# Payload scattered as rows of 64 bytes into wider DRAM tables, and read back with a stride

### What is the reference?

```python
def _gat_conv(h, W_l, al, ar, b, src, dst, n):
    hp = h @ W_l
    el = hp @ al
    er = hp @ ar
    e = jax.nn.leaky_relu(el[src] + er[dst], NEG_SLOPE)
    emax = jax.ops.segment_max(e, dst, num_segments=n)
    ex = jnp.exp(e - emax[dst])
    denom = jax.ops.segment_sum(ex, dst, num_segments=n)
    alpha = ex / denom[dst]
    out = jax.ops.segment_sum(hp[src] * alpha[:, None], dst, num_segments=n)
    return out + b
```

### Which lines change?

A row of a payload table is now 16 words (64 bytes) instead of two. A scatter copies eight neighbouring edges' words of a partition for every row: the first two words are the edge's own, the other fourteen are whatever follows in SBUF and are never read. The payload tile is seven columns longer, so that the last rows have something to copy. The tables are eight times as large, and the padding fill writes all of them (18.4 MB instead of 2.3 MB, in the same pieces of 128 bytes). The load at the start of attention takes words 0 and 1 of every row. It was one DMA, in pieces of 32 bytes (four rows); it is now four DMAs, one for each k, in pieces of 8 bytes.

```diff
+WIDE = 8
@@ setup
-        self.pay = [None, kp("pay1", [P, ET, 2], I32), kp("pay2", [P, FT, 2], I32)]
+        self.pay = [None, kp("pay1", [P, ET + WIDE - 1, 2], I32), kp("pay2", [P, FT + WIDE - 1, 2], I32)]
...
-        self.pay_sorted = [None] + [nc.dram_tensor(f"pay_sorted{g}", (n * GE, 2), I32).ap() for g, n in ((1, NG0), (2, NG1))]
+        self.pay_sorted = [None] + [nc.dram_tensor(f"pay_sorted{g}", (n * GE, 2 * WIDE), I32).ap() for g, n in ((1, NG0), (2, NG1))]
...
+                for q, n in ((1, ET), (2, FT)):
+                    c(nc.vector.memset(self.pay[q][:, n:n + WIDE - 1, :], 0))
@@ sorts
-                        c(v.tensor_copy(self.pay[g][:, :, 1].bitcast(F32), m2))
+                        c(v.tensor_copy(self.pay[g][:, 0:cc, 1].bitcast(F32), m2))
...
-                        c(v.tensor_scalar(self.pay[g][:, :, 0], src, N - 1, None, ALU.min))
+                        c(v.tensor_scalar(self.pay[g][:, 0:cc, 0], src, N - 1, None, ALU.min))
@@ scatter_pool
-                in_=self.pay[g][:, lo + n, :], in_offset=None,
+                in_=self.pay[g][:, lo + n:lo + n + WIDE, :].rearrange("p a b -> p (a b)"), in_offset=None,
@@ attention
-            load_all(sp, [(pay[:, :, :, :].rearrange("p s k c -> p s (k c)"),
-                           self.pay_sorted[gi].rearrange("(s p k) c -> p s (k c)", p=P, k=K))], s_ld)
+            sorted_rows = self.pay_sorted[gi].rearrange("(s p k) c -> p s k c", p=P, k=K)
+            with nc.allow_non_contiguous_dma(reason="two words of each row"):
+                load_all(sp, [(pay[:, :, k, :], sorted_rows[:, :, k, 0:2]) for k in range(K)], s_ld)
...
-            pool.wait_ge(s_ld, 16)
+            pool.wait_ge(s_ld, 16 * K)
...
-            act.wait_ge(s_ld, 16)
+            act.wait_ge(s_ld, 16 * K)
...
-            dve.wait_ge(s_ld, 16)
+            dve.wait_ge(s_ld, 16 * K)
```

### Where does the old version spend its time?

How to read it: one execution, slowest core, us unless ns; L and a number is a source line. 1 busy time by engine, 2 the same in 40 slices (tenths; PEclk the granted TensorE clock), 3 DMA queues, 4 the chain that set the end, 5 groups by cost and what they waited for, 6 DMA issues and landing times. The chain is left out here.

```text
span 11271.6 us, 143716 instructions
## 1 busy us (share of the span) xinstructions
PE 6316.7 (56%) x35637; PEld 4056.4 (36%) x35637; DVE 5536.5 (49%) x18102; ACT 2944.4 (26%) x7323; POOL 6037.6 (54%) x5966
## 2 busy tenths in 40 slices
PE   0000012952211797376777357677327999998799
PEld 0000002921100454254544244454214444444466
DVE  8568001931000223366666456666516777777422
ACT  0000000410000122133333123333105666666311
POOL 3778675065777102466666466666655555555100
PEclk9999999965655898688888678888655555555799
DMA  4111100100000000233334243333302111134100
GB/s 111 24 23 21 22 3 9 45 5 1 21 1 1 0 0 5 53 91 90 90 90 88 35 86 90 90 90 90 40 4 13 10 10 10 10 10 10 20 0 23
DMA packets 478839, 404.06 MB, mean 36 GB/s; under 512 B 295745, under 2 KB 411192, under 8 KB 478520
## 3 DMA queue, kind: packets, MB, share of 16 engines
q0 software_dynamic: 223232, 306.44, 15.6%
q1 hardware_dynamic: 217656, 77.17, 3.6%
q10 hardware_dynamic: 37632, 17.48, 0.6%
HBM read 345.14 MB, written 55.70 MB: 36 GB/s over the span
## 5 line engine op out<-in xcount | busy, mean ns | idle before, releaser
L424 POOL DMA_INDIRECT pay_sorted<-pay,pos x1856 | 1890.1, 1018 | 1868.2 <-PEq L1086 694.0
L725 POOL DMA_INDIRECT G<-tab_gat,pay x2048 | 2042.4, 997 | 1221.2 <-issue 550.8
L725 POOL DMA_INDIRECT G<-tab_rt,pay x1216 | 1158.7, 953 | 953.8 <-PE pU L800 581.1
L759 PE MATMUL pW<-aT,sel 12*128 12x512 bf16 (+1 forms) x1728 | 954.7, 553 | 1038.1 <-ACT aT L818 682.8
L796 PE MATMUL pU<-G,PM 128*128 128x257 f32 x4096 | 1321.2, 478 | 3.9 <-DVE acc L1044 3.9
L260 POOL DMA_INDIRECT attr_sorted<-rows,pos x832 | 944.8, 1136 | 412.5 <-issue 253.4
L1548 DVE TENSOR_TENSOR t<-pO,BL 128x1024 f32<-128x1024 f32 (+1 forms) x130 | 151.2, 1163 | 1898.7 <-PE pO L1495 1008.4
L796 PEld LDWEIGHTS pU<-G,PM 128*128 128x128 f32 x4096 | 918.8, 236 | 229.0 <-issue 33.5
L761 PE MATMUL pW<-low,Nm 128*128 128x128 bf16 x6912 | 964.8, 288 | 0.0
L1495 PE MATMUL pO<-WL,H 128*128 128x256 f32 x2744 | 637.3, 389 | 565.8 <-issue 347.7
L947 DVE TENSOR_TENSOR_SCAN running<-pW,half 128x256 f32<-128x256 f32 x1216 | 767.9, 677 | 363.0 <-ACT half L839 277.6
(11 more groups left out here) (273 smaller groups left out, 11157.4 us busy)
## 6 DMA issues: line engine op xcount, KB each, us to landing
G<-tab_gat,pay POOLq DMA_INDIRECT x2048
pay_sorted<-pay,pos POOLq DMA_INDIRECT x1856
G<-tab_rt,pay POOLq DMA_INDIRECT x1216
attr_sorted<-zattr SPq DMA_DIRECT2D x1, 16896.0 KB
rows<-attr_sorted ACTq DMA_DIRECT2D x256, 66.0 KB
attr_sorted<-rows,pos POOLq DMA_INDIRECT x832
rows<-in_edge_attr_dram SPq DMA_DIRECT2D x51, 256.0 KB
tab_gat<-rows SPq DMA_DIRECT2D x24, 518.0 KB
```

The costliest lines, as they stand in the source:

```text
L424: pool.indirect_dma_start(out=out, out_offset=bass.IndirectOffsetOnAxis(ap=self.pos[g][:, lo + n:lo + n + 1], axis=0), in_=self.pay[g][:, ...
L725: pool.indirect_dma_start(out=G[:, j, k, :], out_offset=None, in_=table, in_offset=bass.IndirectOffsetOnAxis(ap=pay[:, g, k, 0:1], axis=0))\
L759: nc.tensor.matmul(w[:, :], sel[:, h, :], aT[:, j % 2, :], start=True, stop=False)
```

### What were the times without the change?

| what | value |
|---|---|
| time, median of 3 runs | 11345.83 us (11326.6 to 11352.92) |
| the profiled execution's own time | 11273.76 us |
| its span in the profile | 11271.6 us |
| granted TensorE clock, mean | 0.769 of full speed |
| TensorE matmul (PE) busy | 6316.7 us, 56% |
| VectorE (DVE) busy | 5536.5 us, 49% |
| ScalarE (ACT) busy | 2944.4 us, 26% |
| GpSimd (POOL) busy | 6037.6 us, 54% |
| scatter of the payload, line 424 | 1856 DMAs, 1890.1 us of GpSimd |
| gathers, line 725 | 3264 DMAs, 3201.1 us of GpSimd |
| moved by DMA | 404.06 MB, 36 GB/s over the span |

### What did the forecast say?

It took the three attention-opening loads to lie bare on the path, with other engines waiting, and scatters to follow GpSimd's pace. 11346 + 200 (loads) + 10 (fill) = 11556 us; predicted 11555 us, range 11430 to 11700 us.

### Did it help?

Change in run time: +1.5%.

The changed kernel takes 11478.35 us (median of 9 runs, 11462.75 to 11548.77) against 11340.26 us for the kernel before on the same chips (median of 10, 11246.74 to 11352.92). The ratio is 1.0151, with a 95% interval of 1.0121 to 1.0182: slower by about 170 us. (The two medians themselves lie 138 us apart, which is the lower end of that interval.) The profiled execution took 11445.32 us; its span is 11443.3 us, 171.7 us more than the span before.

A forecast was written before the change was run, and what follows sets the result against it.

The forecast's parts named there:

- The price of the load: Loads opening the three attention stages: four times as many pieces at an unchanged price per piece, about 200 us more, all exposed.
- The scatters: Payload scatters: 64-byte rows cost GpSimd the same 974 ns; the other engines' standstill follows GpSimd's pace, so no relief.
- The fill: Padding fill: 125,440 more 128-byte pieces at 0.65 ns, about 80 us of transfer behind the early loads; 10 us allowed.
- The strongest way to the other side: Adapter and expert stages: aligned 64-byte writes drain faster, some 600 us back, about 10950 us; chance of faster 0.13.
- the base: Whole kernel before the change: 11346 us, to which the forecast added its terms.

### Why was the prediction right, and by how much each step?

**The main cause.** The kernel is slower by 1.5% because the load of the payload at the head of the three attention stages is cut into four times as many pieces, and everything in the stage waits for it. VectorE's wait for the three loads grew from 61.9 to 244.8 us, 182.9 us, while the profiled span grew by 171.7 us. With only this load changed, the rows and tables left as they were, the kernel took 1.0153 of the time before (1.0117 to 1.0189), and VectorE waited 245.3 us; with all the rest of the change and the load in 32-byte pieces (which fetches partly the wrong words, at the same amount of work) it took 0.9983 (0.9963 to 1.0003), and VectorE waited 61.0 us.

**The price of the load.** The prediction took the 21.2 us from issue to landing of a load before as the price of its 32,768 pieces, held it to be the same for pieces of 8 bytes, and so expected about 200 us more. The mechanism is right. Behind the first DMA of a stage, each DMA of 32,768 pieces of 8 bytes held the sync engine for 19.2 us, and the one of 38,912 pieces for 22.8 us: 0.59 ns for a piece in both cases, so the time goes with the pieces and not with the number of DMAs. Pieces of 32 bytes out of the wide table landed in 20.8 us for 32,768. So four times the bytes in a piece make no difference that shows. The term was 10% too large because the 21.2 us also hold about 2 us (21.2 less 19.2) that come once for a load and not once for each quarter: 3 x (19.2 + 19.2 + 22.8) is 184 us, and 183 were measured. If each of the 16 DMA engines takes an equal share, 2,048 pieces in 19.2 us, a piece costs one engine 9.4 ns. The Trainium skill, "DMA: Bandwidth & Descriptors", section "Measured (HBM→SBUF, 128 partitions, SWDGE, issued from GpSimd)", tells of a price by number too: it puts the floor of about 0.67 us under a 4 KB DMA down to a minimum of 64 packets, at about 10.5 ns each. That figure is for DMAs issued from GpSimd; for these loads, issued from the sync engine, the measured 9.4 ns holds.

**The scatters.** The prediction said that wide rows would cost GpSimd nothing and relieve nobody. Both held: 974 ns for a scatter before and after, and TensorE busy 34.5 and 36.4 of 200 us beside them. Its reason was that the others stand still because GpSimd issues indirect DMAs one right behind the other, whatever the row. It rested on one slice of 10 us in a burst of gathers, with TensorE at 0 us; the slices just before and after it, in the same burst, have 4.3 and 5.9 of 10 us, so this row alone carried little. What bears the reason out came later. With the same 8-byte rows and a pause of 1.4 us after every second scatter, TensorE beside them was busy 200 of 200 us in the expert stage, and the kernel took 10969.81 us against 11354.33 us in one run each. With at most two scatters allowed in flight, GpSimd hardly ever had to wait in the expert stage, and TensorE stayed at 30 of 200 us; in the stages that write the layers' tables it had to wait after about one scatter in seven, and TensorE was busy 61 of 100 us, against 10 of 120 us before. So small rows as such don't hold the others up, and a break in the issue relieves them. A break also lowers the number of scatters in flight and the rate of writes, and no run here separates the three. What in the chip such unbroken issue takes away from the other engines stays open: between 3400 and 3600 us of the kernel before, ScalarE waits nine times, up to 56.1 us, and VectorE twice, up to 86.7 us, and the trace puts these waits down to "remote", which names no engine.

**The fill.** Ten us were allowed for it, and it cost none: the sort stage's attribute scatter was through 2.8 us earlier than before. This step was 10 us too high, and its size was off the other way: the transfer grew by about 103 us (a small DMA queued right behind the fill was issued by 203.0 us instead of 99.5), where 80 us were estimated from the load's price per piece. That is about 0.8 ns for each of the 125,440 more pieces of 128 bytes, not 0.65. It did not matter because the loads that the scatter needs first had gone ahead in the same queue, and the next one, issued 15 us later than before, still came in time.

**The strongest way to the other side**, that full 64-byte writes would drain faster, did not come: with all but the load changed the time is the same to within 0.4%. The 600 us put on it were an estimate without a row beside it; with a pause after every second scatter and the standstill gone from the expert stage, the gain was 385 us in one run, and that stage then waited for its scatters (TensorE 0 us busy from 3600 to 4000 us).

The predicted 11555 us lies 77 us, or 0.7%, above the measured 11478. Of that, 28 us are the two terms above (18 of the loads, 10 of the fill) and 6 us the base (11346 us were assumed, 11340 measured). Another 33 us lie between two ways of comparing the same runs: the ratio of 1.0151 on 11340 us would be 11511 us, and the median is 11478. The last 10 us are about what the span grew less than VectorE's wait (171.7 against 182.9 us).

### What carries over to other kernels?

A load in pieces of a few bytes is priced by the number of pieces: 0.59 ns each here, whether of 8 or of 32 bytes, and a layout that cuts the pieces four times smaller makes the load nearly four times longer. It matters where the load opens a stage with nothing to do beside it; the growth of the fill, off the path, cost nothing. Before the shape of a scatter is changed to free the engines beside it, its pace is worth a try: here a pause after every second one gave 3.4% in one run, and the shape gave nothing.

### What was not expected of the hardware?

A pause of GpSimd of 1.4 us after every two indirect DMAs turns TensorE beside it, in the expert stage, from 30 to 36 busy us of 200 into 200 of 200, with the granted clock going from 0.57 to 1.00; the scatters only slow from one in 1.3 us to one in 1.83 us. Even far fewer pauses help: with at most two scatters allowed in flight, GpSimd waited 15 times, 25 us in all, among some 105 scatters beside the first layer's table, and that stage took 172 us where it took 230.
